# Two expert layers with gathered tokens held in TensorE's array, and one query stage's loads in groups

### What does this kernel compute?

```python
# layer 0
k = S // E * CAPACITY                                  # 128 // 8 * 2 = 32
affinity = jnp.transpose(jax.nn.softmax(logits, axis=-1), (0, 2, 1))
gating, idx = jax.lax.top_k(affinity, k)
x_in = x[bidx, idx]
h = silu(einsum('bekd,eid->beki', x_in, w_gate)) * einsum('bekd,eid->beki', x_in, w_up)
x_e = einsum('beki,edi->bekd', h, w_down)
out = jnp.zeros_like(x).at[bidx, idx].add(gating[..., None] * x_e)
# layer 2
k = int(CAPACITY_FACTOR * N / E)                       # 16
route_vals, routes = jax.lax.top_k(softmax(xf @ Ws + bs, axis=-1).T, k)
xin = xf[routes]
h = gelu(einsum('ekd,edf->ekf', xin, W1) + b1[:, None, :])
out = (einsum('ekf,efd->ekd', h, W2) + b2[:, None, :]) * route_vals[..., None]
final = zeros.at[routes.reshape(-1)].add(out.reshape(-1, D))
# layer 3, cross-attention: the projections that its query stage prepares
q_in = x @ Wq + lora(x, q_down, q_up, q_alpha)
k_in = org_ctx @ Wk + lora(org_ctx, k_down, k_up, k_alpha)
v_in = org_ctx @ Wv + lora(org_ctx, v_down, v_up, v_alpha)
out = attention(q_in, k_in, v_in) + attention(q_in, ipa_ctx @ Wk_ipa, ipa_ctx @ Wv_ipa)
```

### What was edited?

`gathered_experts` replaces `expert_ffn` in layers 0 and 2 and wraps the attention stage ahead of it. Its weight buffers exist already during that attention, which issues the first 14 (layer 0) or 10 (layer 2) of the weight loads behind its own. After the routing, a 0/1 matrix of tokens by slots (32 slots per expert) gathers each expert's tokens by a product; the gathered tokens of one expert are the array's 32 columns, and its weights stream through in rows of 512 (first products) or 256 numbers (second products). Four experts, at columns 0, 32, 64 and 96, follow one another in the order of issue. The activations are turned by transposes, and a last product scatters the results to the tokens. In layer 0 the second group's last matrices go to buffers that the first group's products have read. In layer 3's query stage the loads are split into four semaphores on two queues (SyncE's and ScalarE's), the key products come first, and each group of products waits for its own loads.

```diff
+            load(k_downT[:], a[n + "k_down_T"], "k_loads")
+            load(k_up[:], a[n + "k_up"], "k_loads")
             for i, which in enumerate("qkv"):
-                load(alpha[:, i:i + 1], row_view(a[f"{n}{which}_alpha"], 0, 1))
-            load(wkT[:], a[n + "Wk_T"].rearrange("(i p) c -> p i c", p=128))
-            load(k_downT[:], a[n + "k_down_T"])
-            load(k_up[:], a[n + "k_up"])
-            load(v_downT[:], a[n + "v_down_T"])
-            load(v_up[:], a[n + "v_up"])
-            load(g.wv_a[:], a[n + "Wv"][0:128, :])
-            load(g.wv_b[:], a[n + "Wv"][128:C, :])
-            load(wk_ipa_a, a[n + "Wk_ipa"][0:128, :])
-            load(wk_ipa_b, a[n + "Wk_ipa"][128:C, :])
-            load(wv_ipa_a, a[n + "Wv_ipa"][0:128, :])
-            load(wv_ipa_b, a[n + "Wv_ipa"][128:C, :])
-            load(ipa_a[:], a["ctxT"][0:128, NK - IPA:NK])
-            load(ipa_b[:], a["ctxT"][128:C, NK - IPA:NK])
+                load(alpha[:, i:i + 1], row_view(a[f"{n}{which}_alpha"], 0, 1), "k_loads")
+            load(wkT[:], a[n + "Wk_T"].rearrange("(i p) c -> p i c", p=128), "k_loads")
+            load(v_downT[:], a[n + "v_down_T"], "v_loads")
+            load(v_up[:], a[n + "v_up"], "v_loads")
+            load(g.wv_a[:], a[n + "Wv"][0:128, :], "v_loads")
+            load(g.wv_b[:], a[n + "Wv"][128:C, :], "v_loads")
...
             norm_tensor(pe, g, st)
-            pe.wait_ge(sem("loads"), LOADS)
-            pe.wait_ge(sem("xnT"), 1)
-
-            for k in range(DG):
-                last = pe.matmul(bank(g, 0, 0, T)[0:RANK, :], q_down[:, k, :], g.xnT[:, k, :],
-                                 start=(k == 0), stop=(k == DG - 1))
-            last.then_inc(sem("qd_in_psum"), 1)
-
+            pe.wait_ge(sem("k_loads"), 16 * 6)
             for i in range(IG):
                 if i >= 2:
                     pe.wait_ge(sem("wk"), i - 1)
                 pe.matmul(bank(g, 1 + i % 2, 0, C), k_up[:, i * 128:i * 128 + 128], k_downT[:], start=True, stop=True)\
                   .then_inc(sem("wk_in_psum"), 1)
+            pe.wait_ge(sem("q_loads"), 16 * 3)
+            pe.wait_ge(sem("xnT"), 1)
+            for k in range(DG):
+                last = pe.matmul(bank(g, 0, 0, T)[0:RANK, :], q_down[:, k, :], g.xnT[:, k, :],
+                                 start=(k == 0), stop=(k == DG - 1))
+            last.then_inc(sem("qd_in_psum"), 1)
+            pe.wait_ge(sem("v_loads"), 16 * 4)
...
+            pe.wait_ge(sem("ipa_loads"), 16 * 6)
...
+            load(q_down[:], a[n + "q_down"].rearrange("(k p) n -> p k n", p=128), "q_loads")
+            load(q_up[:], a[n + "q_up"], "q_loads")
+            load(wq[:], a[n + "Wq"].rearrange("(k p) n -> p k n", p=128), "q_loads")
+            load(wk_ipa_a, a[n + "Wk_ipa"][0:128, :], "ipa_loads")
+            load(wk_ipa_b, a[n + "Wk_ipa"][128:C, :], "ipa_loads")
+            load(ipa_a[:], a["ctxT"][0:128, NK - IPA:NK], "ipa_loads")
+            load(ipa_b[:], a["ctxT"][128:C, NK - IPA:NK], "ipa_loads")
+            load(wv_ipa_a, a[n + "Wv_ipa"][0:128, :], "ipa_loads")
+            load(wv_ipa_b, a[n + "Wv_ipa"][128:C, :], "ipa_loads")
...
             sp.dma_start(wo[:], a[n + "wo"].rearrange("(k p) n -> p k n", p=128)).then_inc(sem("late"), 16)
+            g.load_ahead(sp)
...
             sp.dma_start(bo[:], row_view(a[n + "b_out"], 0, D)).then_inc(sem("late"), 16)
+            g.load_ahead(sp)
...
+def gathered_experts(layer, attention, ahead, router, w1, w2, picks, w_up=None, router_bias=None, b1=None, b2=None,
+                     gelu=False):
+    SL = 32
+    G = 128 // SL
+    ALL_W2 = w_up is None
+    FIRST_W = [(name, e) for e in range(G) for name in ((w1, w_up) if w_up else (w1,))]
+    LAST_W = [(name, e) for e in range(G, E) for name in ((w1, w_up) if w_up else (w1,))]
+    LOADS = FIRST_W + [(w2, e) for e in range(G)] + LAST_W + [(w2, e) for e in range(G, E)]
...
+            def load_ahead(sp):
+                sp.dma_start(router_w[:], a[n + router].rearrange("(k p) e -> p k e", p=128))\
+                  .then_inc(wst.sem("small"), 16)
...
+                for name, e in LOADS[:ahead]:
+                    load_weights(sp, name, e)
...
+                for name, e in LOADS[ahead:]:
+                    if name == w2 and e >= G and not ALL_W2:
+                        sp.wait_ge(sem("inner_in_psum"), 2)
+                    load_weights(sp, name, e)
...
+                pe.matmul(bank(g, 1, 0, E), upto[:], pickedT[:], start=True, stop=True).then_inc(sem("rank_in_psum"), 1)
+                pe.wait_ge(sem("slots"), 1)
+                for k in range(DG):
+                    last = pe.matmul(bank(g, 5, k * E * SL, (k + 1) * E * SL), g.xn[:, k * 128:k * 128 + 128],
+                                     slots[:].rearrange("t e s -> t (e s)"), start=True, stop=True, skip_group_check=True)
+                last.then_inc(sem("xgT_in_psum"), 1)
...
+                def inner_products(group, half):
+                    mine = range(group * G, group * G + G)
+                    for e in mine:
+                        pe.wait_ge(landed(f"w1_{e}"), W1_LANDED)
+                    if w_up:
+                        at_least(pe, sem("act"), 2 * (group - 1) + half + 1)
+                    first = True
+                    if b1:
+                        pe.wait_ge(sem("owner"), 1)
+                        pe.matmul(gate_bank(group, half), owner[:, group * G:group * G + G, :].rearrange("o e s -> o (e s)"),
+                                  b1_rows[:, half * HALF:half * HALF + HALF], start=True, stop=False,
+                                  skip_group_check=True)
+                        first = False
+                    for out, buf in ((gate_bank(group, half), w1_buf), (up_bank(half), up_buf))[:2 if w_up else 1]:
+                        for k in range(DG):
+                            for e in mine:
+                                rows = slice(e % G * SL, e % G * SL + SL)
+                                col = k * FF + half * HALF
+                                last = pe.matmul(out[rows, :], xgT[:, k, e * SL:e * SL + SL],
+                                                 buf[:, e, col:col + HALF], start=(first and k == 0),
+                                                 stop=(k == DG - 1), skip_group_check=True)
+                    last.then_inc(sem("inner_in_psum"), 1)
...
+                def back(group):
+                    mine = range(group * G, group * G + G)
+                    for e in mine:
+                        pe.wait_ge(landed(f"w2_{e}"), 16)
+                    pe.wait_ge(sem("actT"), 2 * group + 2)
+                    for j in range(FG):
+                        for e in mine:
+                            rows = slice(e % G * SL, e % G * SL + SL)
+                            last = pe.matmul(bank(g, 4 + group, 0, D)[rows, :], actT[:, group, j, rows],
+                                             w2_of(e)[:, j * D:j * D + D], start=(j == 0), stop=(j == FG - 1),
+                                             skip_group_check=True)
+                    last.then_inc(sem("back"), 1)
+
+                def spread(group):
+                    pe.wait_ge(sem("y"), group + 1)
+                    pe.matmul(bank(g, 6, 0, D), scatterT[:, group, :], y[group][:], start=(group == 0 and not b2),
+                              stop=(group == 1)).then_inc(sem("spread"), 1)
+
+                inner_products(0, 0)
+                inner_products(0, 1)
+                pe.wait_ge(sem("scatter"), 1)
+                for group in range(2):
+                    last = pe.transpose(bank(g, 4, group * T, group * T + T),
+                                        scatter[:, group * G:group * G + G, :].rearrange("t e s -> t (e s)"), g.ident)
+                last.then_inc(sem("scatterT_in_psum"), 1)
+                turn(0, 0)
+                inner_products(1, 0)
+                turn(0, 1)
+                inner_products(1, 1)
+                pe.wait_ge(sem("scatterT"), 1)
+                back(0)
+                if b2:
+                    pe.matmul(bank(g, 6, 0, D), weightsT[:], b2_rows[:], start=True, stop=False)
+                turn(1, 0)
+                turn(1, 1)
+                spread(0)
+                back(1)
+                spread(1)
...
+                for _ in range(picks // 8):
+                    link(dve.max(best[:], source[:]))
+                    link(dve.match_replace(left[:], best[:], source[:], -1.0))
+                    source = left
+                dve.tensor_scalar(picked[:], left[:], 0.0, None, ALU.is_lt).then_inc(sem("picked"), 1)
...
+                link(dve.tensor_tensor(place[:], bank(g, 1, 0, E), pickedT[:], ALU.mult))
+                dve.tensor_tensor(slots[:], place[:].unsqueeze(2).to_broadcast([T, E, SL]),
+                                  count[:].unsqueeze(1).to_broadcast([T, E, SL]), ALU.is_equal).then_inc(sem("slots"), 1)
...
+                def take(group):
```

(52 more changed lines are left out.)

197 lines of the change are left out of this document (added).

### Where does the old version spend its time?

The page is one execution under the profiler, slowest core; times in us unless marked ns, Lnnn a source line. Parts: engine busy times, 40 slices in busy tenths (PEclk is TensorE's granted clock), DMA queues, the critical chain, the costliest instruction groups (busy, mean ns, idle before and its releaser), DMA issues. The chain is left out here.

```text
span 3182.9 us, 66757 instructions
## 1 busy us (share of the span) xinstructions
PE 2882.6 (91%) x27158; PEld 2426.1 (76%) x27158; DVE 1842.5 (58%) x3245; ACT 1340.0 (42%) x2197; POOL 408.3 (13%) x575
## 2 busy tenths in 40 slices
PE   7999789995979995779996789999999999999968
PEld 6999647773947775647774758999999999999857
DVE  5665478865268873568882424555555555555433
ACT  4555347770137772237772203344334434434311
POOL 3444300001000000000000022020110202000000
PEclk9999879997979996879997859999999999999869
DMA  5889697733687741577751623010101010000026
GB/s 170 329 305 344 256 239 187 185 95 112 238 191 182 187 116 30 203 180 190 179 136 48 214 70 82 1 41 1 41 1 41 1 41 1 1 1 1 18 75 218
DMA packets 193698, 394.02 MB, mean 124 GB/s; under 512 B 30480, under 2 KB 161937, under 8 KB 182638
## 3 DMA queue, kind: packets, MB, share of 16 engines
q1 hardware_dynamic: 179853, 344.12, 37.0%
q10 hardware_dynamic: 13540, 45.60, 3.7%
HBM read 290.13 MB, written 99.52 MB: 122 GB/s over the span
## 5 line engine op out<-in xcount | busy, mean ns | idle before, releaser
L878 DVE TENSOR_REDUCE L_xattn_tops<-psum 128x1 f32<-128x896 f32 x672 | 704.6, 1084 | 176.5 <-PE psum L704 174.8
L801 ACT ACTIVATE L_xattn_probs<-psum 128x512 f32<-128x512 f32 x1176 | 612.5, 601 | 343.9 <-PE psum L717 341.6
L1877 DVE TENSOR_SCALAR_CACHE_REDUCE L_units_raw<-psum 128x448 f32<-128x448 f32 x448 | 277.4, 619 | 461.2 <-PE psum L1793 458.7
L1837 ACT ACTIVATE L_units_raw<-L_units_raw,L_units_negmax 128x896 f32<-128x896 f32 x224 | 221.7, 1037 | 592.4 <-DVE L_units_negmax L1887 592.4
L1813 PE MATMUL psum<-wide_tokens,L_units_high 128*128 128x386 f32 x1568 | 456.9, 358 | 1.4 <-DVE L_units_low L1896 1.4
L704 PE MATMUL psum<-L_xattn_keys,L_xattn_q_stack 96*128 96x448 bf16 (+1 forms) x1344 | 389.1, 373 | 58.4 <-DMA L_xattn_q_stack<-query_parts 22.9
L717 PEld LDWEIGHTS psum<-L_xattn_q_stack,L_xattn_keys 99*128 99x128 bf16 (+1 forms) x4704 | 308.0, 98 | 169.7 <-issue 76.6
L717 PE MATMUL psum<-L_xattn_q_stack,L_xattn_keys 99*128 99x128 bf16 (+1 forms) x4704 | 405.8, 222 | 6.3 <-POOL L_xattn_q_stack L850 2.2
L1814 PE MATMUL psum<-wide_tokens,L_units_low 128*128 128x194 f32 x1568 | 395.5, 252 | 0.0
L733 PE MATMUL psum<-L_xattn_probs,L_xattn_values 128*17 128x128 f32 x9408 | 330.8, 276 | 2.2 <-issue 2.0
L1813 PEld LDWEIGHTS psum<-wide_tokens,L_units_high 128*128 128x128 f32 x1568 | 294.8, 188 | 11.2 <-DVE L_units_low L1896 1.6
(11 more groups left out here) (449 smaller groups left out, 3985.7 us busy)
## 6 DMA issues: line engine op xcount, KB each, us to landing
key_parts<-proj_parts SPq DMA_DIRECT2D x84, 672.0 KB, 4.4
L_xattn_keys<-key_parts SPq DMA_DIRECT2D x252, 224.0 KB, 4.4
L_xattn_keys<-key_parts SPq DMA_DIRECT2D x252, 168.0 KB, 3.6
L_ffn_w<-in_L_ffn_W SPq DMA_DIRECT2D x32, 1024.0 KB, 5.6
values_scratch<-held ACTq DMA_DIRECT2D x12, 1904.0 KB, 10.1
L_xattn_values<-values_scratch SPq DMA_DIRECT2D x45, 476.0 KB, 6.9
values_scratch<-proj_values ACTq DMA_DIRECT2D x9, 1904.0 KB, 9.1
L_ffn_w<-in_L_ffn_w SPq DMA_DIRECT2D x16, 1024.0 KB, 7.2
```

The costliest lines, as they stand in the source:

```text
L801: act.activation(group_probs(k), score_bank(k), ACT.Exp).then_inc(sem("probs"), 1)
L878: dve.tensor_reduce(tops[:, h % 2, 2 * c + w:2 * c + w + 1], top_slot(n), AX.XY, ALU.max)\
L1837: act.activation(half, half, ACT.Exp, bias=new).then_inc(sem("probs"), 1)
L1877: dve.tensor_scalar(raw[u % 2][:, s * SUB:s * SUB + width], bank(g, s % 2, 0, width), 0.0, None, ALU.add, ALU.max, accum_out=tops[:, h, s: ...
```

### How fast was the old version?

| what | value |
|---|---|
| time, median of 3 runs | 3182.09 us (3175.96 to 3183.64) |
| the profiled execution | 3184.66 us, span 3182.9 us |
| TensorE busy in the span | 2882.6 us (91%) |
| mean granted TensorE clock | 0.921 |
| layer 0 expert stage, first norm instruction to last addition | 775.64 to 879.2 us |
| layer 2 expert stage, the same | 1741.42 to 1820.2 us |
| layer 3 query stage, first load issued to first product on loaded data | 1821.25 to 1839.87 us |

### What was expected?

TensorE was taken to bound both expert stages, and waiting for all nineteen loads the start of layer 3's query stage. Savings of 45, 26 and 10 us sum to 81, giving 3101 us; predicted 3100 us, range 3078 to 3125.

### What happened to the run time?

The edit saved 2.5% of the run time.

The changed kernel takes 3101.95 us (median of 4 runs, 3090.51 to 3107.47) against 3182.47 us before: a ratio of 0.9746, 95% interval 0.9713 to 0.978. It is faster by some 80 us. The profiled execution has a span of 3104.5 us.

What follows compares the result with a forecast made beforehand.

Steps and rivals of the forecast that it cites:

- the factor of four: Expert products of layers 0 and 2: four experts fit side by side, so a pass costs a quarter, 0.035 against 0.136 us.
- Layer 0 was forecast at 60 us and 45 less: Layer 0's expert stage: routing, products, turns and tail take 60 us instead of 105, 45 less.
- The routing ahead of the products: Layer 0's expert stage: the gather needs the routing first, an estimated 17 us formerly hidden behind the first products.
- 35 us in a mixed clock: Layer 0's expert stage: its products take 35 us with the TensorE clock mixed.
- turns and tail: Layer 0's expert stage: what remains beside routing and products takes 8 us.
- Layer 2 was forecast at 53 us and 26 less: Layer 2's expert stage: 79 us become 53, 26 less, with all its weights landing in time.
- The weights were forecast to land about when they are needed: Layer 0: 10 MB left need 33 us at 320 GB/s; last four blocks start 13 us before use, which about fits.
- The step that failed is layer 3: Layer 3's query stage: key group lands some 8 us after the start instead of 19, others behind work; 10 us less.
- The strongest way to the other side: Expert stages: no overlap, clock at 0.50; layer 0 about 200 us, layer 2 about 140, kernel 3330; slower given 0.03.

### Why the prediction came out as it did

The main cause of the 80 us is that four experts' products run at once in the array, with the early loads of the weights as the condition. Before, a pass of 256 columns took 30.4/128 = 0.24 us; with the gathered tokens of four experts at different columns, 64 such passes took 3.64 us, 0.057 each. TensorE's products in layer 0 fell from 98 to 27 us and that stage from 104.73 to 48.92 us, layer 2's from 79.88 to 50.38. Issuing the same products expert by expert, with nothing else changed, put the kernel at 3142.0 us, 40 us up, although the overlap was only partly undone. Where four passes of 512 columns did run one by one in that run they took 1.74 us, as long as sixteen side by side in the changed kernel (1.72). With the products side by side but no weights loaded ahead, the kernel took 3137.3 us, 35 us up. The forecast read the factor of four from the cross-attention's products of 17 columns, which take a quarter per pass (0.035 us against 0.136); that held for 512-column passes in float32 as well (1.72 us for sixteen against 1.74 for four). Passes of 256 columns show it too, 0.24 to 0.057 us per pass.

The terms, point by point:

- Layer 0 was forecast at 60 us and 45 less; it took 48.92 and gave 55.8. The routing ahead of the products was put at 17 us and took 14.6 (776.49 to 791.04). The products were put at 35 us in a mixed clock, the author's estimate, a term that no run shows; they took 27, with the granted clock at 1.00 about six us after they began (0.56 on average from 791 to 797 us, 1.00 from 797 to 813). What remains, turns and tail, was put at 8 us and took 7.6, with a wait of 1.75 us in it.
- Layer 2 was forecast at 53 us and 26 less; it took 50.38 and gave 29.5. Here the clock stayed at the lower level for the first 20 us of the products (0.50 from 1704 to 1724 us), so that three of the four groups of first products took 3.64 us for 16 passes and only the last took 1.92.
- The weights were forecast to land about when they are needed; the only wait was 1.75 us, for the four blocks that reuse buffers. This rests on the early loads: with none, layer 0 waited 9.16 and 24.42 us for weights.
- The step that failed is layer 3: "the key group, under 1 MB, lands some 8 us after the start instead of 19 ... 10 less". The first product came 19.4 us after the first load, and with the old loads put back alone the kernel took 3101.96 us, the same. The estimate allowed the key group nothing for sharing the DMA engines, but the change also put 2.8 MB on a second queue at the same moment: between the issue and the landing of the key group's 768 KB load, the second queue moved 2.63 MB and the first 1.41 MB. In the kernel before, on a single queue, the same load landed 5.8 us after its issue; beside the second queue it took 17 us. With the same four groups on one queue the first product came after 9.2 us and the stage was 9.1 us shorter (kernel 3092.34 us). With the second queue held until the key group had landed, the key products started after 9.8 us, but the query products then waited 9.22 us for their own loads, which now ran beside those left on the first queue, and the stage was as long as ever (99.68 us against 100.07).

So the total, 3102 against a forecast of 3100, is closer than its terms, and that is luck: the expert stages gave 14 us more than forecast, and layer 3 gave none of its 10. The strongest way to the other side, no overlap and half clock throughout, did not happen; the half clock did, for some 20 us in layer 2 (0.50 granted from 1704 to 1724 us).

What stays open: what the split of the loads on two queues is worth to within a few us, since the first product came 18.6 and 26.4 us after the first load in two profiled executions with the old loads, and 17.0, 18.0 and 19.4 us in three with the split. A kernel with all passes strictly one by one was not run; what the overlap is worth against it is an estimate from the four passes that did run so.

### What carries over to other kernels?

Here a product whose stationary side is 32 columns wide left room for three more: with four side by side a pass of 256 columns took 0.057 us, against 0.24 before. So gather the tokens, hold them, stream the weights, and issue in an order that goes to other columns with every product; with 16 passes in a row at the same columns, 8.9 and 7.3 us became 23.0. A stage that shrinks like this needs its data ahead of it: without the early loads layer 0 waited 9.16 and 24.42 us for weights. Start the loads in the stage before, and look at the stretch's DMA share first. The second queue was no second set of engines here: with both at work, from the issue of the key load to the first product, the engines moved 237 GB/s, against 218 and 273 with the old loads on one queue. One queue in the order of need made the stage 9 us shorter, while two queues, or a second one held back until the first group had landed, only moved the wait from one group to another.

### What was not expected of the hardware?

- Overlap across columns survived some passes in a row at the same columns. When each expert's passes were issued together instead of in turn with the three others, 4 in a row lost nothing (layer 2's first products, 12.9 us either way), 8 ran in pairs (layer 0's first products), and 16 took 23.0 us instead of 7.3 (layer 2's second products).
- TensorE was busy 19.15 of 21 us in layer 2's first products, and the granted clock was 0.51 (1704 to 1725 us); in layer 0 the clock was 1.00 some 6 us after the products began. In another run, with the same instructions in this stage, layer 2's products also reached 1.00 within 6 us (0.52 from 1693 to 1699 us, 1.00 from 1699 to 1705), and the stage took 45.88 us instead of 50.38. The profiles do not show what set them apart.
- With layer 3's nineteen loads on one queue, the engines moved 273 GB/s in one execution and 218 in another, and the first product came 18.6 and 26.4 us after the first load.
